# Attention and quantised feed-forward: zeroing by DMA copies, W2's maximum taken before the projections, other staging and PSUM places

### What is the reference?

```python
q = apply_axial_rope((layernorm(x) @ Wq).reshape(b, n, 32, 8), pos)
k, v = split(ctx @ Wkv)
k = apply_axial_rope(k, pos)
w = softmax(einsum('bqhd,bkhd->bhqk', q, k) / sqrt(8))
x = x + einsum('bhqk,bkhd->bqhd', w, v) @ Wout + bout
# fake_quant(x, s, lo, hi) = clip(round(x / s), lo, hi) * s
sw1, sw2 = max(abs(W1)) / 7, max(abs(W2)) / 7
h = fake_quant(layernorm(x), s1, -8, 7) @ fake_quant(W1, sw1, -8, 7).T + b1_q
x = x + fake_quant(relu(h), s2, 0, 15) @ fake_quant(W2, sw2, -8, 7).T + b2_q
```

### Which lines change?

`qk`: ScalarE clears one quarter (array 1 of buffer 0) in two parts, and nine DMA copies inside SBUF carry the zeros to the other places that need them; W2 is loaded between them. W2's maximum and scale move to before and inside the projections, as does ScalarE's first rounding pass over W2; W1's maximum is transposed in bank 4, W2's in bank 6. The f16 halves of the later blocks are staged in parts of `xT` (laid out by block now) and in `hl_buf`, and no longer in `w2f`; `q_st` of buffer 1 moves to the table array. The maxima of the logits are transposed in bank 7, after the first half of the product with v, and the wait that this replaces at the second group of maxima goes; transposition and output projection wait for each other's bank instead.

```diff
-    xT = proj_or_probs[:, :].rearrange("p (k t) -> p k t", k=KD)
+    xT = proj_or_probs[:, :].rearrange("p (c k t) -> p c k t", c=NWIDE, k=KD)
...
-        (q_st0[:, :], hl_or_h[:, 0:TRIPLES * CHUNK])))
-
-
-    w2_stage = [w2f[:, i * 2 * WIDE:(i + 1) * 2 * WIDE].bitcast(f16) for i in range(2)]
+        (q_st0[:, :], trig_or_ffn[:, 4 * WIDE:4 * WIDE + TRIPLES * CHUNK // 2].bitcast(f16))))
+
+
+    xT_stage = [proj_or_probs[:, c * 2 * WIDE:(c + 1) * 2 * WIDE].bitcast(f16) for c in range(NWIDE)]
     hl = [[b.rearrange("p (a e t) -> p a e t", a=2, e=2) for b in pair] for pair in (
         hl_buf,
-        w2_stage,
-        [proj_or_probs[:, i * TOK:i * TOK + 2 * WIDE].bitcast(f16) for i in range(2)],
-        w2_stage)]
+        (xT_stage[1], xT_stage[0]),
+        (xT_stage[2], hl_buf[1]),
+        (xT_stage[3], hl_buf[0]))]
...
+            def zero_around(array):
+                for j in range(3):
+                    for heads in (slice(0, TRIPLES * j), slice(TRIPLES * j + SHARE[j], HEADS)):
+                        if heads.stop > heads.start:
+                            sp.dma_start(qk[ROWS * j:ROWS * j + ROWS, array, 0, heads, :].rearrange("r h t -> r (h t)"),
+                                         qk[ROWS * j:ROWS * j + ROWS, 0, 1, heads, :].rearrange("r h t -> r (h t)")
+                                         ).then_inc(ld_zero, 16)
+
+            sp.wait_ge(zeros_ok, 2)
+            zero_around(0)
+            sp.dma_start(w2f.rearrange("p (k n) -> p k n", k=FT),
+                         t["w2"].rearrange("(k p) n -> p k n", p=P)).then_inc(ld_w2, 16)
+            zero_around(1)
+            sp.dma_start(qk[0:KROWS, 1, 1, :, :].rearrange("r h t -> r (h t)"),
+                         qk[0:KROWS, 0, 1, :, :].rearrange("r h t -> r (h t)")).then_inc(ld_zero, 16)
...
             store_scratch(0)
+            sp.wait_ge(ld_zero, ZEROED)
+            sp.wait_ge(pad_ok, 3)
             sp.wait_ge(scr_ok[0], STORES)
-            sp.wait_ge(zeros_ok, 2)
-            sp.wait_ge(pad_ok, 3)
             load_max_k(0, 0)
             load_max_q(0, 0)
-            sp.wait_ge(zeros_ok, 4)
             load_main(0, 0)
             store_scratch(1)
-            sp.wait_ge(zeros_ok, 6)
+            sp.wait_ge(scr_ok[1], STORES)
             load_max_k(1, 1)
             store_scratch(2)
-            sp.wait_ge(pad_ok, 4)
-            load_max_q(1, 1)
-            store_scratch(3)
             sp.wait_ge(v_clear, 2)
             sp.wait_ge(v_ones, 2)
             sp.wait_ge(vhi_ok, NWIDE)
             sp.wait_ge(vlo_ok, NWIDE)
             load_v(0, 0)
-            sp.wait_ge(zeros_ok, 8)
-            sp.wait_ge(rot_half, 4 * NWIDE)
+            store_scratch(3)
+            sp.wait_ge(pad_ok, 6)
+            load_max_q(1, 1)
             load_main(1, 1)
             sp.wait_ge(prod_half, 4 * NWIDE)
             sp.dma_start(w1f.rearrange("p (k n) -> p k n", k=KD),
                          t["w1"].rearrange("(k p) n -> p k n", p=P)).then_inc(ld_wf, 16)
-            sp.wait_ge(scr_ok[1], STORES)
             sp.wait_ge(scr_ok[2], STORES)
             sp.wait_ge(scr_ok[3], STORES)
-            sp.dma_start(w2f.rearrange("p (k n) -> p k n", k=FT),
-                         t["w2"].rearrange("(k p) n -> p k n", p=P)).then_inc(ld_w2, 16)
...
-            pool.wait_ge(scr_ok[0], STORES)
...
                 for g in range(GROUPS):
                     pool.wait_ge(phi_ok, GROUPS * (4 * it + ph) + g + 1)
                     cols = slice(512 * g, 512 * g + 512)
+                    if isinstance(it, int) and it == 0 and g == 0:
+                        pool.wait_ge(scr_ok[2 + ph], STORES)
...
-            def clear_part(i):
-                nc.scalar.activation(qk_words[:, i * ZP:(i + 1) * ZP], zero[:, 0:1].to_broadcast([P, ZP]),
-                                     ACT.Copy).then_inc(zeros_ok, 1)
-
             act.wait_ge(zero_ok, 1)
-            for i in (2, 3):
-                clear_part(i)
+            for i in range(2):
+                part = qk[:, 0, 1, i * HEADS // 2:(i + 1) * HEADS // 2, :].rearrange("p h t -> p (h t)").bitcast(f32)
+                nc.scalar.activation(part, zero[:, 0:1].to_broadcast([P, HEADS * CHUNK // 4]), ACT.Copy
+                                     ).then_inc(zeros_ok, 1)
...
-                if n == NWIDE - 1:
-                    act.wait_ge(scr_ok[1], STORES)
+                if w and n > 1:
+                    act.wait_ge(scr_ok[0], STORES)
...
-            for i in (0, 1, 6):
-                clear_part(i)
             for n in range(NWIDE):
                 high_part(n, 1)
                 if n + 1 < NWIDE:
                     xT_copy(n + 1)
                 high_part(n, 0)
-                if n < 3:
-                    clear_part((7, 4, 5)[n])
                 if n + 1 < NWIDE:
                     v_high(n + 1)
                 if n + 2 < NWIDE:
                     norm1(n + 2)
+                if n == 1:
+                    act.wait_ge(isw_ok[1], 1)
+                    nc.scalar.activation(w2f[:, :], w2f[:, :], ACT.Identity, scale=ISW[:, 1:2], bias=rnd[:, 0:1]
+                                         ).then_inc(wr_ok, 1)
             def weight_round():
-                act.wait_ge(isw_ok, 2)
-                nc.scalar.activation(w2f[:, :], w2f[:, :], ACT.Identity, scale=ISW[:, 1:2], bias=rnd[:, 0:1]
-                                     ).then_inc(wr_ok, 1)
                 act.wait_ge(wr_ok, 1)
...
-                        act.wait_ge(scr_ok[2], STORES)
+                        act.wait_ge(scr_ok[1], STORES)
...
                     exps(*l, (0,))
+                    high_probs(*l, (0,))
                 if m:
                     max_copy(*m)
-                if l:
-                    high_probs(*l, (0,))
...
-                if isinstance(it, int) and it == 0 and j == 3:
+                if isinstance(it, int) and it == 0 and j == 1:
...
+            weight_max(1)
             dve.wait_ge(tab_sb, 8)
             for n in range(NWIDE):
                 products(n, 1)
...
                 v_low(n)
                 products(n, 0)
                 k_low(n)
+                if n == 0:
+                    weight_scale(1)
...
                     if j == 2:
                         weight_scale(0)
                         weight_round()
+                    if j == 3:
                         weight_clip(0)
-                        weight_max(1)
-                    if j == 3:
-                        weight_scale(1)
...
+                if n == 1:
+                    pe.wait_ge(vhi_ok, 1)
+                    pe.wait_ge(vlo_ok, 1)
+                    weight_max_row(1)
                 x_transposes(n)
+                if n == 1:
+                    pe.wait_ge(wma_ok[1], 1)
...
-                if g == 1 and not (isinstance(it, int) and p < 1):
-                    pe.wait_ge(m_sb, p)
...
             def max_transpose(it, ph):
                 p = 4 * it + ph
                 pe.wait_ge(s_nat, p + 1)
-                T.transpose(ps[0:HEADS, 1, 0:P], nmax_h[:, ph % 2, 0:HEADS], ident[:, :]).then_inc(m_ps, 1)
+                if not (isinstance(it, int) and p < 4):
+                    pe.wait_ge(x1_ok, p - 3)
+                T.transpose(ps[0:HEADS, 7, DIM:DIM + P], nmax_h[:, ph % 2, 0:HEADS], ident[:, :]).then_inc(m_ps, 1)
...
+                if not isinstance(it, int) or p + 4 <= TILES:
+                    pe.wait_ge(m_sb, p + 4)
...
+                if not tail:
+                    max_logits(it, j, 0)
+                if a:
+                    if isinstance(it, int) and it == 0 and j == 3:
+                        pe.wait_ge(wma_ok[0], 1)
+                    attend(*a, 0)
                 if m:
                     max_transpose(*m)
-                if not tail:
-                    max_logits(it, j, 0)
-                if isinstance(it, int) and it == 0 and j in (2, 3):
-                    weight_max_row(j - 2)
-                if a:
-                    attend(*a, 0)
...
+                if isinstance(it, int) and it == 0 and j == 2:
+                    weight_max_row(0)
...
+            def weight_max_row(i):
+
+                pe.wait_ge(wm_ok[i], 1)
+                T.transpose(ps[:, (4, 6)[i], 0:P], wmax[:, i:i + 1].to_broadcast([P, P]), ident[:, :]
+                            ).then_inc(wm_ps[i], 1)
...
-                dve.wait_ge(wm_ps, i + 1)
-                V.tensor_reduce(wmaxa[:, i:i + 1], ps[:, 6, i * P:(i + 1) * P], AX.X, ALU.max).then_inc(wma_ok, 1)
-                dve.wait_ge(wma_ok, i + 1)
+                dve.wait_ge(wm_ps[i], 1)
+                V.tensor_reduce(wmaxa[:, i:i + 1], ps[:, (4, 6)[i], 0:P], AX.X, ALU.max).then_inc(wma_ok[i], 1)
+                dve.wait_ge(wma_ok[i], 1)
```

More of the change, by code:

```diff
@@ L194, in _build @@
     scr_ok = [sem(f"scr{n}_ok") for n in range(NWIDE)]
-    zero_ok, zeros_ok = sem("zero_ok"), sem("zeros_ok")
+    zero_ok, zeros_ok, ld_zero = sem("zero_ok"), sem("zeros_ok"), sem("ld_zero")
```

(41 more changed lines are left out.)

### What does the profiler show before the change?

The page is one execution under the profiler, slowest core; times in us unless marked ns, Lnnn a source line. Parts: engine busy times, 40 slices in busy tenths (PEclk is TensorE's granted clock), DMA queues, the critical chain, the costliest instruction groups (busy, mean ns, idle before and its releaser), DMA issues.

```text
span 250.2 us, 5904 instructions
## 1 busy us (share of the span) xinstructions
PE 179.3 (72%) x2110; PEld 121.9 (49%) x2114; DVE 165.0 (66%) x342; ACT 161.8 (65%) x255; POOL 128.6 (51%) x118
## 2 busy tenths in 40 slices
PE   0696969884151042576989799999998669799994
PEld 0172436361130041454667576667766437376663
DVE  2684758595690069794678587878889496767342
ACT  5757898763331024178778688888888553978850
POOL 1495539977831008054677577777788666100000
PEclk9999899979555555555999999999999855999999
DMA  6940016799999970303749594959570000011213
GB/s 148 345 154 0 1 50 191 181 196 341 290 252 298 273 208 2 89 3 84 141 113 207 97 194 96 206 108 205 116 157 16 0 3 0 0 45 42 83 47 126
DMA packets 35562, 31.95 MB, mean 128 GB/s; under 512 B 6206, under 2 KB 32728, under 8 KB 35544
## 3 DMA queue, kind: packets, MB, share of 16 engines
q1 hardware_dynamic: 35124, 31.48, 50.5%
q10 hardware_dynamic: 420, 0.24, 0.3%
HBM read 18.73 MB, written 10.49 MB: 117 GB/s over the span
## 4 chain that ended last, share of the span: by engine, by line
PE 23%; DVE 20%; POOL 16%; ACT 16%; issue 13%; SPq 5%; DMA 4%; ACTq 1%; POOLq 0%; DVEq 0%
POOL proj_or_probs L480 9%; PE ps L1119 5%; PE ps L1226 5%; POOL rot_or_w L439 5%; ACT qk L517 4%; DVE nmax L848 3%; DMA trig_or_ffn<-in_w 3%; ACT trig_or_ffn L669 3%; DVE prod_or_out L809 3%; PE ps L1214 2%; PE ps L1094 2%; PE ps L1079 2%; DVE o_buf L871 2%; DVE wmax L759 2%; ACT xln_or_v L543 2%
## 5 line engine op out<-in xcount | busy, mean ns | idle before, releaser
L480 POOL TENSOR_TENSOR proj_or_probs<-ctx_or_p,proj_or_probs 128x512 f16<-128x512 f32 x64 | 75.0, 1173 | 58.6 <-ACT proj_or_probs L611 57.4
L599 ACT ACTIVATE ctx_or_p<-ps 128x512 f32<-128x512 f32 x64 | 38.0, 593 | 43.4 <-PE ps L1094 42.5
L848 DVE TENSOR_REDUCE nmax<-ps 128x8 f32<-128x512 f32 x64 | 43.7, 690 | 19.1 <-PE ps L1079 18.3
L611 ACT ACTIVATE proj_or_probs<-ctx_or_p 128x512 f16<-128x512 f32 x64 | 40.3, 629 | 2.2 <-ACT mrow L619 0.7
L439 POOL TENSOR_TENSOR rot_or_w<-prod_or_out 128x512 f32<-128x512 f32 x16 | 22.0, 1395 | 13.2 <-DVE prod_or_out L809 12.9
L1119 PE MATMUL ps<-xln_or_v,proj_or_probs 128*128 128x36 f16 x768 | 25.5, 183 | 0.1
L1119 PEld LDWEIGHTS ps<-xln_or_v,proj_or_probs 128*128 128x128 f16 x768 | 22.6, 99 | 3.5 <-issue 0.7
L1079 PE MATMUL ps<-qk,q_st 96*64 96x192 f16 (+2 forms) x208 | 14.5, 262 | 12.7 <-DVE nmax L848 9.6
L809 DVE TENSOR_TENSOR prod_or_out<-ps,trig_or_ffn 128x512 f32<-128x512 f32 x32 | 19.9, 682 | 4.9 <-ACT trig_or_ffn L563 3.3
L1143 PE MATMUL ps<-wo,o_buf 128*128 128x256 f32 x64 | 20.8, 454 | 0.0
L1034 PE MATMUL ps<-proj_or_probs,proj_w_or_b 128*128 128x512 f32 x32 | 16.2, 655 | 4.1 <-ACT proj_or_probs L534 2.5
(11 more groups left out here) (141 smaller groups left out, 338.5 us busy)
## 6 DMA issues: line engine op xcount, KB each, us to landing
qk_scr<-w2f SPq DMA_DIRECT2D x12, 256.0 KB, 3.3
qk<-qk_scr SPq DMA_DIRECT2D x16, 176.0 KB, 3.6
xln_or_v<-v_all SPq DMA_DIRECT2D x16, 144.0 KB, 3.2
out_y<-prod_or_out SPq DMA_DIRECT2D x8, 256.0 KB, 2.1
x_sb<-in_x SPq DMA_DIRECT2D x1, 1536.0 KB, 9.3
qk_scr<-hl_or_h SPq DMA_DIRECT2D x6, 256.0 KB, 2.5
qk_scr<-proj_or_probs SPq DMA_DIRECT2D x6, 256.0 KB, 3.4
qk<-qk_scr SPq DMA_DIRECT2D x16, 88.0 KB, 4.7
```

What stands on the lines that cost most here:

```text
L480: nc.gpsimd.tensor_tensor(p_lo[:, ph % 2, cols], p32[:, g, :], p_hi[:, ph % 2, cols], ALU.subtract).then_inc(plo_ok, 1)
L599: nc.scalar.activation(p32[:, g, :], ps[:, 2 + g % 2, :], ACT.Exp, scale=SM_SCALE).then_inc(exp_ok, 1)
L611: nc.scalar.activation(p_hi[:, ph % 2, 512 * g:512 * g + 512], p32[:, g, :], ACT.Copy).then_inc(phi_ok, 1)
L848: V.tensor_reduce(nmax[:, ph % 2, HG * g:HG * g + HG], ps[:, g % 2, :].rearrange("p (h k) -> p h k", k=SEQ), AX.X, ALU.max, negate=True).t ...
```

### What were the times without the change?

| | |
|---|---|
| median of 3 runs | 252.89 us |
| profiled execution, its own time | 251.96 us |
| span of its trace | 250.2 us |
| PE busy | 179.3 us (72%) |
| DVE busy | 165.0 us (66%) |
| ScalarE (ACT) busy | 161.8 us (65%) |
| GpSimd (POOL) busy | 128.6 us (51%) |
| granted PE clock, 68 to 118 us | 0.50 |
| granted PE clock, 118 to 192 us | 0.99 |

### What happened to the run time?

The edit cost 0.94% of the run time.

The changed kernel takes 254.72 us (median of 20 runs, 251.34 to 257.53) against 252.41 us for the kernel before in the same series (20 runs): the ratio is 1.0094, with a 95% interval of 1.005 to 1.0138. It is slower by about 1%, where 233 us was forecast. Ratios here are of the executions in the faster of two states, medians are of all runs, so a ratio need not be that of the medians beside it. The profiled execution took 253.72 us, its span is 251.9 us.

The account below looks back on a forecast made before the run. It took the DMA engines, saturated from about 50 to 88 us with W1's load landing last, to bound the start. Gains of 12 + 3 + 2 + 4 = 21 us, minus 1, gave 233 us, range 223 to 244.

Parts of the forecast that it names:

- The moved transposition saves PE's stalls: Steady attention steps: PE no longer stalls for the maxima, 3.9 us in 11 waits, about 4 us less over the loop.
- its slack should bear: Steady steps: the maxima's row is transposed about 1.2 us later, claimed to fit within its slack.
- Without six clears the stores start about 5 us sooner: Before attention: six of eight ScalarE clears removed, three of them 5.40 us on the chain; scratch stores start about 5 us sooner.
- W2's maximum costs at most 1 us: On DVE before the products: W2's maximum, expected done by about 23 us when the tables are ready, at most 1 us late.
- W1 lands near 77 us: Start of attention: W1's load, which releases DVE, lands near 77 us instead of 88.67, 11 to 12 us sooner.
- W2 no longer competes with W1: DMA before attention: W2's 1 MB no longer competes with W1's load, counted within the 11 to 12 us.
- W2's maximum, the clip and the first rounding pass leave the stretch behind W1: Behind W1's landing: W2's maximum (2.21 us) and clip (0.7 us) save 3 us, ScalarE's first pass over W2 2 to 3.
- The way to end slower: W2 some 10 us late holds all products; each of 16 steps waits 1 us for its DMA: about 256 us; slower 0.04.

### Why was the prediction wrong?

The forecast was 233 us; the kernel took 254.72 us against 252.41 (ratio 1.0094). The main cause is that two parts lost time where a gain had been forecast. The moved transposition of the maxima makes the steady steps longer: put alone into the kernel before, it makes that kernel slower, at 257.41 us (ratio 1.0325, 1.0188 to 1.0463). And W1, on which DVE waits at the start of attention, landed 6.1 us later instead of 12 us sooner, so the start could not pay for that.

1. *The moved transposition saves PE's stalls, about 4 us over the loop, and its row "is transposed about 1.2 us later, which its slack should bear".* The stalls did go, and every second step shortened from 5.96 to about 5.5 us. The slack was not there. One queue issues the rows and the chunk loads in order, and q's load for the next chunk stands behind a row. That row, copied 0.7 to 0.9 us later than before, pushes both past the step that needs them (the next row, within the long step, comes 1.3 to 3.1 us later). PE then waited 9.1 us for rows and q's loads between 118 and 192 us, the steps at chunk starts grew to 6.6 to 10.1 us (6.0 to 7.6 before), and the eleven steps from tile 4 to tile 15 took 76.8 us instead of 68.2. With the old order put back in the changed kernel they took 70.9 us and the whole 250.22 us. The sign was to be had beforehand. The same view of PE's waits that gave the 3.9 us, in the kernel before (total us, times, longest):

   ```profile
   PE ps L1094 <- DMA qk<-mrow: 1.2, 1, 1.2
   PE ps L1079 <- DMA q_st<-qk_scr: 0.7, 1, 0.7
   PE ps L1079 <- DMA hl_or_h<-qk_scr: 0.6, 2, 0.4
   ```

   It held 1.2 us for a row and 1.3 us for q's loads (`hl_or_h` is the second buffer of q there), so in some steps these paths had no slack left.

2. *Without six clears the stores start about 5 us sooner, and W2's maximum costs at most 1 us.* They started 1.0 us later, and both sizes were wrong. W2's maximum, placed ahead of the first products, waited 6.99 us for W2, which landed at 26.9 us behind the copies and the first loads; the products began at 29.12 us instead of 23.18. And the three clears of 5.40 us had never held the first stores for 5 us: DVE, whose low half goes into the same stores, waited 3.20 us for them in the kernel before.

   ```profile
   34.34 1.23 DVE L753 TENSOR_TENSOR hl_or_h<-rot_or_w,hl_or_h 128x1024 f16<-128x1024 f32 x1 [3.20 <-ACT hl_or_h L553]
   ```

   With the maximum moved behind the first q products the kernel took 251.63 us and W1 landed 4.4 us sooner than in the changed kernel, some 2 us of it, by an estimate, because the tables came 1.8 us early in that profile. The maximum's 2.3 us then still stand ahead of the low half: with this edit, the old steady order and no new wait in the queue, the products began at 23.32 us, as before the change, and the first store was issued at 34.69 us, 1.0 us sooner than in the kernel before.

3. *W1 lands near 77 us.* From the first store to W1's landing the DMA engines had 49.8 us of work in the kernel before (53.02 us at a share of 0.94) and 51.2 in the changed one (58.19 us at 0.88). The lines, before and after (window, its length, busy us and count of PE, PEld, DVE, ACT, POOL, granted PE clock, DMA share, GB/s):

   ```profile
   35.65:88.67 53.02, 26.96 (x130) 15.08 (x129) 30.25 (x45) 23.82 (x30) 30.45 (x22) 0.71 0.94 252
   36.64:94.83 58.19, 28.62 (x160) 16.75 (x160) 33.71 (x49) 25.53 (x34) 33.66 (x25) 0.72 0.88 227
   ```

   The forecast allowed some 46 us from an earlier start. Even stores started 5 us sooner, with no idle time behind them, would by an estimate from these sums have landed W1 at 80 to 82 us. That W2 no longer competes with W1 gave nothing that shows: W1's load took 7.27 us from issue to landing with W2's load issued right behind it (81.40 and 81.94 us), and 10.36 us without. The changed queue order also cost on its own: a new wait for the landing of block 1's stores held the issue for 3.5 us, and without it W1 landed 3.8 us sooner and the kernel took 251.47 us. With both start edits and the old steady order together W1 still landed at 90.0 us, 4.8 us sooner than in the changed kernel and 1.3 us later than in the kernel before. Why the drain takes 55.3 us there and not 53.0 was not isolated, and 1.3 us is less than the 3.0 us by which W1's landing differs between two profiles with the same start.

4. *W2's maximum, the clip and the first rounding pass leave the stretch behind W1: 5 us.* The stretch did shorten, by more than was forecast: between W1's landing and tile 4 the changed kernel gained 10.3 us (21.95 us against 32.29; from 6.1 us behind to 4.2 us ahead). With the old steady order put back it took 23.96 us, at the same mean granted clock as before (0.52), so 8.3 of the 10.3 us come with the changed start; with the moved transposition alone in the kernel before it stayed at 32.2 us. Which part of the early weight work gives the time beyond 5 us was not isolated. This gain, with 2.7 us at the end that were not followed up, is why the loss at the start and the loss in the steady steps come out as only 1%.

5. *The way to end slower.* The prediction named both mechanisms, a late W2 and late rows, and put 256 us on them, with a chance of 0.04 for slower. (By its own terms, 252.9 less 21 plus 10 plus 16, the sum is 258.) Both happened, each in part: W2 held the products 5.9 us, not 10, and every second step waited, not each. What failed was the weighing of them, not the list.

With the old steady order, the later W2 maximum and no wait in the queue, the rest of the change gives 244.87 us (ratio 0.9782, 0.9675 to 0.9889): about 2% faster than the kernel before once the three are undone. In its profile the gain lies behind W1: W1 lands 1.3 us later than before, the stretch up to tile 4 is 8.4 us shorter, the steady steps take 2.4 us longer and the end 1.9 us less. What the zeroing by copies is worth by itself was not measured.

Open: whether the transposition's place on PE or the row copy's place on ScalarE carries the steady loss, since they were only put back together; and how the long steps divide into DMA waits and the lower clock behind them (9.1 us of waits, and four of the five long steps at a mean clock of 0.66 to 0.81). Rows also share the DMA engines with the chunk loads: a row issued at 161.92 us took 4.4 us to release PE where 1.9 is the median. How much of the loss is this and how much the order of issue is open too.

### What carries over to other kernels?

Before work on one engine is moved later in a loop, list everything that hangs on its result, above all the DMAs that an in-order queue issues behind it, and look in the view of waits for short waits on them: a wait of even a few tenths of a microsecond in the kernel before means that at this place the slack is already gone. Count a transfer's slack up to its landing, which takes longer behind other loads, and not to its issue. Work that waits for a load should stand behind the work that does not, even if the load is expected just in time. An operation on the chain is worth no more than what waits for it: 5.40 us of clears had held DVE for 3.20. When a stretch is bound by draining a DMA queue, an estimate of the earliest end is the first issue plus the engines' summed busy time (share times length), and not the old end minus the time saved on other engines.

### What did the runs show of the hardware?

The nine copies inside SBUF were slow to land: the 1.5 MB one took 19.0 us from issue and the ones of 160 to 352 KB 9.9 to 11.5 us, while W2's 1 MB between them took 13.9 us. With W2's load they kept the DMA engines at a share of 0.93 up to the first store, where it had been 0.38.

The loss of a step is not the wait alone. In an 8.98 us step of the changed kernel PE waited 2.4 us for DMAs and was busy for 0.82 of the first 2.80 us; from 168.2 to 171.5 us, busy all the time, it was granted 0.50, the lower of its two levels (1.2 GHz), and then the upper again (0.81 in the mean of the step). In its neighbours, without such waits, the clock was 1.00. A wait does not always lower it: a step with 1.5 us of waits had a mean clock of 0.79, but one of the kernel before with 1.8 us had 1.00.
